# Shared stages and query stage: weights in column pieces in order of use, residual rows resident, expert rows added first

**Profile.** One profiled execution on the slowest core, in us unless ns is written; L12 is line 12 of the kernel. 1 busy time (PEld: TensorE's weight loads), 2 busy tenths in 40 slices (PEclk: granted clock), 3 DMA queues, 4 the chain that ended last, 5 costly groups with the idle time before them and its releaser, 6 DMA issues. The chain is left out here.

```text
span 2457.4 us, 34829 instructions
## 1 busy us (share of the span) xinstructions
PE 2017.6 (82%) x12066; PEld 1804.4 (73%) x12066; DVE 1258.1 (51%) x2845; ACT 984.9 (40%) x1847; POOL 385.0 (16%) x454
## 2 busy tenths in 40 slices
PE   4554599439995999999999999275999999869966
PEld 3443599326775989989889898175999999758855
DVE  4554355368863555455455565233666666422333
ACT  4543466135453443333333333021666666421110
POOL 0224333222200001011010010101212121101230
PEclk9777799769997999999999999587999999979988
DMA  4443366545534212221220310234667776453361
GB/s 148 128 129 89 108 185 181 146 139 159 180 127 150 102 72 55 68 73 33 86 71 32 79 50 21 80 119 147 212 227 247 229 245 231 145 163 95 107 166 59
DMA packets 153526, 312.27 MB, mean 127 GB/s; under 512 B 36806, under 2 KB 51302, under 8 KB 153392
## 3 DMA queue, kind: packets, MB, share of 16 engines
q1 hardware_dynamic: 108312, 223.87, 27.8%
q0 software_dynamic: 35040, 59.24, 9.5%
q10 hardware_dynamic: 10040, 27.39, 3.5%
HBM read 210.63 MB, written 99.62 MB: 126 GB/s over the span
## 5 line engine op out<-in xcount | busy, mean ns | idle before, releaser
L77 PE MATMUL ex_gu<-ex_x_hi,ex_w_hi 128*128 128x256 f32 x744 | 211.0, 284 | 3.8 <-issue 3.8
L79 PE MATMUL ex_gu<-ex_x_hi,ex_w_lo 128*128 128x256 f32 x744 | 211.1, 284 | 0.0
L78 PE MATMUL ex_gu<-ex_x_lo,ex_w_hi 128*128 128x256 f32 x744 | 210.3, 283 | 0.0
L1683 ACT ACTIVATE q_ex<-q_qp,q_minus 128x376 f32<-128x376 f32 x128 | 73.3, 573 | 336.9 <-PE q_qp L79 336.9
L1756 DVE SCALAR_TENSOR_TENSOR q_sq<-q_qp,q_more,q_ex 128x376 f32<-128x376 f32 x128 | 77.8, 608 | 248.9 <-ACT q_ex L1686 248.2
L77 PE MATMUL q_qp<-q_x_hi,q_wq_hi 128*128 128x376 f32 x512 | 172.2, 336 | 23.2 <-DVE q_wq_lo L1749 23.2
L78 PE MATMUL q_qp<-q_x_lo,q_wq_hi 128*128 128x376 f32 x512 | 172.1, 336 | 0.0
L79 PE MATMUL q_qp<-q_x_hi,q_wq_lo 128*128 128x376 f32 x512 | 171.9, 336 | 0.0
L77 PE MATMUL q_wp<-q_wo_hi,q_a_hi 128*125 128x512 f32 x384 | 164.3, 428 | 0.0
L78 PE MATMUL q_wp<-q_wo_lo,q_a_hi 128*125 128x512 f32 x384 | 153.9, 401 | 0.0
L79 PE MATMUL q_wp<-q_wo_hi,q_a_lo 128*125 128x512 f32 x384 | 153.3, 399 | 0.0
(11 more groups left out here) (402 smaller groups left out, 5919.4 us busy)
## 6 DMA issues: line engine op xcount, KB each, us to landing
ex_w_raw<-ffn_w SPq DMA_DIRECT2D x31, 1408.0 KB
ex_w_raw<-ffn_w SPq DMA_DIRECT2D x31, 512.0 KB
y<-ex_y ACTq DMA_DIRECT2D x31, 512.0 KB
tok_y<-te_y SPq DMA_DIRECT2D x27, 512.0 KB
tr_xn<-x SPq DMA_DIRECT2D x8, 937.5 KB
tok_xn<-tr_xn SPq DMA_DIRECT2D x8, 937.5 KB
xT_hi<-kv_x_hi SPq DMA_DIRECT2D x8, 752.0 KB, 6.1
xT_lo<-kv_x_lo SPq DMA_DIRECT2D x8, 752.0 KB, 12.7
```

The costliest lines, as they stand in the source:

```text
L77: eng.matmul(out, w_hi, x_hi, start=first, stop=False)
L78: eng.matmul(out, w_hi, x_lo, start=False, stop=False)
L79: return eng.matmul(out, w_lo, x_hi, start=False, stop=last)
L1683: a.activation(ex[:, z, :], qp[:, z, 0:BN], ACT.Relu, bias=minus[:, h:h + 1], scale=-1.0).then_inc(neg_done, 1)
```

**Timings so far.**

| What | us |
|---|---|
| median of 3 runs (2455.29 to 2455.66) | 2455.43 |
| the profiled execution: its own time / its span | 2459.07 / 2457.4 |
| TensorE busy, VectorE, ScalarE | 2017.6, 1258.1, 984.9 |
| query stage: first weight load issued at | 756.96 |
| "fa": first weight load issued at / first matmul at | 1591.05 / 1604.9 |
| "fb": first weight load issued at / first matmul at | 2142.75 / 2160.94 |
| "fb": TensorE waiting for split hidden values, 3 times (longest 12.4) | 17.6 |

**Reference program.**

```python
q = hidden_states @ Wq.T + bq                       # 16 heads of 128
sq = elu_plus_one(q)                                # attention: sq @ kv / norm per head
return attn @ Wo.T                                  # h = h + attention
...
sgate = jax.nn.sigmoid(xf @ shgate_w)[:, None]
sh = jax.nn.silu(xf @ shw_gate) * (xf @ shw_up) @ shw_down      # 704 hidden
out = out + (sgate * sh)                            # out: two expert rows a token, weighted
# h = h + out
```

**Change tried.** In all three stages the weights are laid out in memory so that one load brings all contraction rows of a few columns: 256 columns of Wq (two heads), 256 rows of Wo, one hidden chunk of the shared weights. The first activations are issued after the first piece. In the shared stages the second weight comes chunk by chunk on the sync engine's queue, the accumulator is read at chunk 0 of the next sequence (before: chunk 1), the residual rows of every sequence have their own buffer, expert rows are added into them at chunks 1 to 3 ahead of the shared part, the two early sequences' rows go with sequences 3 and 4, and a sequence is stored tile by tile after the shared part's add.

```diff
@@ attend_phase
-    QH, OH = PIECE // HD, PIECE // D
-    START = [("q", 0, k) for k in range(KT)]
-    LATER = [("o", 0), ("o", 1), ("q", 1, 0), ("q", 1, 1), ("o", 2), ("q", 1, 2), ("q", 1, 3)] + \
-        [("o", i) for i in range(3, NH // OH)]
-    PIECES = START + LATER
+    QW = 2 * HD
+    NPIECE = NH // 2
+    PIECES = [("q", 0), ("q", 1), ("o", 0)] + [(kind, c + lag) for c in range(1, NPIECE) for kind, lag in (("q", 1), ("o", 0))
+                                               if c + lag < NPIECE]
+    START = 1
...
-        wq_hi = sb("wq_hi", [P, KT, NH * HD], F32R)
-        wq_lo = sb("wq_lo", [P, KT, NH * HD], F32R)
+        wq_hi = sb("wq_hi", [P, NPIECE, KT, QW], F32R)
+        wq_lo = sb("wq_lo", [P, NPIECE, KT, QW], F32R)
...
         def piece(i):
 
-            kind, c, *k = PIECES[i]
+            kind, c = PIECES[i]
+            at = slice(c * PIECE, (c + 1) * PIECE)
             if kind == "q":
-                cols = slice(c * PIECE, (c + 1) * PIECE)
-                return wq[k[0] * P:(k[0] + 1) * P, cols], raw[:, i % RING, :], wq_hi[:, k[0], cols], wq_lo[:, k[0], cols]
-            hs = slice(c * OH, (c + 1) * OH)
-            return wo_v[:, hs, :], raw[:, i % RING, :].rearrange("p (h n) -> p h n", n=D), wo_hi[:, hs, :], \
-                wo_lo[:, hs, :]
+                return wq[:, at], raw[:, i % RING, :], wq_hi[:, c].rearrange("p k n -> p (k n)"), \
+                    wq_lo[:, c].rearrange("p k n -> p (k n)")
+            return wo[:, at], raw[:, i % RING, :], wo_hi[:, 2 * c:2 * c + 2, :].rearrange("p h n -> p (h n)"), \
+                wo_lo[:, 2 * c:2 * c + 2, :].rearrange("p h n -> p (h n)")
...
             for i in range(len(PIECES)):
-                if i == 3:
+                if i == 1:
                     load_x(0)
                 if i >= RING:
                     sp.wait_ge(wlo_done, i - RING + 1)
...
-                if b == 0 and h % QH == 0:
-                    pe.wait_ge(wlo_done, PIECES.index(("q", h // QH, KT - 1)) + 1)
-                hd = slice(h * HD, (h + 1) * HD)
+                if b == 0 and h % 2 == 0:
+                    pe.wait_ge(wlo_done, PIECES.index(("q", h // 2)) + 1)
...
                 for k in range(KT):
-                    mm = three(pe, qp[:, z, 0:BN], wq_hi[:, k, hd], wq_lo[:, k, hd], x_hi[:, b % 2, k, :],
+                    mm = three(pe, qp[:, z, 0:BN], wq_hi[:, h // 2, k, hd], wq_lo[:, h // 2, k, hd], x_hi[:, b % 2, k, :],
...
-                if b == 0 and h % OH == 0:
-                    pe.wait_ge(wlo_done, PIECES.index(("o", h // OH)) + 1)
+                if b == 0 and h % 2 == 0:
+                    pe.wait_ge(wlo_done, PIECES.index(("o", h // 2)) + 1)
...
-            for i in range(len(START)):
+            for i in range(START):
                 split(i)
...
-                if n < len(LATER):
-                    split(len(START) + n)
+                if START + n < len(PIECES):
+                    split(START + n)
@@ shared_phase
-    PARTS = (slice(0, 6 * P), slice(6 * P, 2 * w2.shape[0]))
+    RW = 3
     R = 4
     join = y_d is not None
-    ORDER = list(seqs[:3]) + [u for u in range(B) if u not in seqs] + list(seqs[3:]) if join else list(seqs)
+    WIDE = [2 * P] * (CH - 1) + [P]
+    AT = [sum(WIDE[:c]) * KT for c in range(CH + 1)]
+    NS = len(seqs)
+    REST = [u for u in range(B) if u not in seqs] if join else []
+    GROUPS = [[u] + (REST[m - 1:m] if m else []) for m, u in enumerate(seqs)]
+    ORDER = [u for group in GROUPS for u in group]
+    DONE = [[ORDER.index(u) for u in group] for group in GROUPS]
+    NO = len(ORDER)
+
+    to = dst if join else h_d
...
-        base = sb("base", [TP, 3, BT, D])
+        base = sb("base", [TP, NO, BT, D])
...
-            def load_base(m):
-                if m >= 3:
-                    sp.wait_ge(stored[m % 3], 16 * (m // 3))
-                sp.dma_start(base[:, m % 3], rows(h_d, ORDER[m])).then_inc(base_in[m % 3], 16)
-
-            def store(m):
-                sp.wait_ge(out_done if join else acc_done, (m + 1) * BT)
-                sp.dma_start(rows(dst if join else h_d, ORDER[m]), base[:, m % 3]).then_inc(stored[m % 3], 16)
-
-            for i in range(NW):
-                if i >= 3:
-                    sp.wait_ge(wlo_done, i - 2)
-                cols = PARTS[i // KT]
-                sp.dma_start(raw[:, i % 3, 0:cols.stop - cols.start],
-                             w1[i % KT * P:(i % KT + 1) * P, cols]).then_inc(w_in[i % 3], 16)
-                if i == 2:
-                    load_x(0)
-                if i == 4:
-                    load_base(0)
+            def load_base(o):
+                sp.dma_start(base[:, o], rows(h_d, ORDER[o])).then_inc(base_in[o], 16)
+
+            def load_w1(c):
+                if c >= RW:
+                    sp.wait_ge(wlo_done, c - RW + 1)
+                sp.dma_start(raw[:, c % RW, 0:AT[c + 1] - AT[c]], w1[:, AT[c]:AT[c + 1]]).then_inc(w_in[c % RW], 16)
+
+            def load_w2(c):
+                ps = part(c)
+                sp.dma_start(w2_raw[ps, c, :], w2[c * P:c * P + ps.stop - ps.start, :]).then_inc(w2_in[c], 16)
+
+            def store(o):
+                u = ORDER[o]
+                if u in seqs:
+                    m = seqs.index(u)
+                    for t in range(BT):
+                        sp.wait_ge(acc_done, m * BT + t + 1)
+                        i = u * BT + t
+                        sp.dma_start(to[i * TP:(i + 1) * TP, :], base[:, o, t, :]).then_inc(stored, 16)
+                else:
+                    sp.wait_ge(y2_done, (o + 1) * BT)
+                    sp.dma_start(rows(to, u), base[:, o]).then_inc(stored, 16)
+
+            load_w1(0)
+            load_x(0)
+            load_w1(1)
+            load_w2(0)
+            load_w1(2)
+            load_w2(1)
+            load_base(0)
+            for c in range(3, CH):
+                load_w1(c)
+                load_w2(c - 1)
+            load_w2(CH - 1)
             load_x(1)
-            for m in range(1, min(3, len(ORDER))):
-                load_base(m)
+            for o in DONE[1]:
+                load_base(o)
             for m in range(1, NS + 1):
                 if m + 1 < NS:
                     load_x(m + 1)
-                for o in ended(m - 1):
+                    for o in DONE[m + 1]:
+                        load_base(o)
+                for o in DONE[m - 1]:
                     store(o)
-                    if o + 3 < len(ORDER):
-                        load_base(o + 3)
-            for z in range(3):
-                count = len([m for m in range(len(ORDER)) if m % 3 == z])
-                if count:
-                    sp.wait_ge(stored[z], 16 * count)
+            sp.wait_ge(stored, 16 * (BT * NS + NO - NS))
...
-                            pool.wait_ge(out_done, i - R + 1)
+                            pool.wait_ge(y2_done, i - R + 1)
...
+                if m == 0:
+                    pe.wait_ge(wlo_done, c + 1)
...
-                    cols = slice((2 * c + half) * P, (2 * c + half + 1) * P)
                     for k in range(KT):
-                        if m == 0 and half == 0 and c in (0, 3):
-                            pe.wait_ge(wlo_done, (c // 3) * KT + k + 1)
-                        mm = three(pe, gu[:, n % 2, half, 0:BN], w1_hi[:, k, cols], w1_lo[:, k, cols],
+                        cols = slice(AT[c] + k * WIDE[c] + half * P, AT[c] + k * WIDE[c] + (half + 1) * P)
+                        mm = three(pe, gu[:, n % 2, half, 0:BN], w1_hi[:, cols], w1_lo[:, cols],
                                    x_hi[:, m % 2, k, :], x_lo[:, m % 2, k, :], k == 0, k == KT - 1)
...
-            act.dma_start(w2_raw[:, 0:CH - 1, :], w2[0:(CH - 1) * P, :].rearrange("(c p) n -> p c n", p=P))\
-                .then_inc(w2_in, 16)
-            act.dma_start(w2_raw[HALF:P, CH - 1, :], w2[(CH - 1) * P:, :]).then_inc(w2_in, 16)
...
-            def split(i):
-                cols = PARTS[i // KT]
-                act.wait_ge(w_in[i % 3], 16 * (i // 3 + 1))
-                a.activation(w1_hi[:, i % KT, cols], raw[:, i % 3, 0:cols.stop - cols.start],
+            def split(c):
+                act.wait_ge(w_in[c % RW], 16 * (c // RW + 1))
+                a.activation(w1_hi[:, AT[c]:AT[c + 1]], raw[:, c % RW, 0:AT[c + 1] - AT[c]],
                              ACT.Copy).then_inc(whi_done, 1)
 
             def split2(c):
-                act.wait_ge(w2_in, 32)
+                act.wait_ge(w2_in[c], 16)
                 a.activation(w2_hi[part(c), c, :], w2_raw[part(c), c, :], ACT.Copy).then_inc(w2hi_done, 1)
 
-            for i in range(KT):
-                split(i)
+            for c in range(2):
+                split(c)
             for n in range(NS * CH):
...
-                if 2 * n < KT:
-                    split(KT + 2 * n)
-                    split(KT + 2 * n + 1)
+                if n + 2 < CH:
+                    split(n + 2)
                 if n < CH:
                     split2(n)
...
```

(128 more changed lines are left out.)

**Predicted.** TensorE was taken to bound all three changed stages once running, so the gain is its waits and late starts: 6 + 5 + 8 + 12 + 17 + 3 + 30 + 6 + 2 = 89 us less, so 2366 us, range 2345 to 2388.

**After the run.** The kernel now needs 3.2% less time.

The changed kernel takes 2376.06 us (median of 4 runs, 2375.04 to 2381.01) against 2455.55 us: ratio 0.968, 95% interval 0.9664 to 0.9697, 79.5 us less. The profiled execution took 2375.04 us, its span is 2373.4 us.

A forecast was written before the change was run, and what follows sets the result against it.

The forecast's parts named there:

- Starts of the stages: Start of the query, first shared and last stages: 0.5 MB fetched before the first matmul saves 6, 5 and 8 us.
- The first sequence of the last stage: Last stage's first sequence: weight pieces in order of use cut 17.6 us of waiting for split hidden values to 5, saving 12.
- The accumulator: Boundary between sequences: reading it one chunk earlier removes five waits of 16.5 us, saving 17 us, and 3 in first shared stage.
- Expert rows and the end: Last stage: resident rows and spread gathers save 30 of 33 us; fewer final adds and tiled stores save 6.
- 10 in all for the first shared stage: First shared stage: 5 us at its start, 3 at the sequence boundary and 2 at its end.
- The feared way to slower: Gathers of all 24 tiles in VectorE's order cost 88 us; with shared DMA denying 31, 2485 us; chance of slower 0.03.
- its terms: Last stage's loop: 17 us from the accumulator read earlier and 30 us from the expert rows.

**Why the prediction was right, and where one term missed.**

**The main cause.** The change makes the kernel 79.5 us faster, and 50.9 of them lie in the loop of the last shared stage, from the second sequence on: TensorE is now busy 173.98 of 175.00 us there. With the old weight pieces put back alone, this loop takes 172.1 us as well, so the residual and expert rows and the accumulator's read won all of it. Two things did it. With the accumulator read one chunk later again, TensorE waits for it five times, 3.0 us each, and the loop takes 22.4 us more (194.5 against 172.1). The other 28.5 us go back to the three sequences' worth of expert rows that the kernel before added in one place: the two sequences around it took 110.9 us, where two take about 81 with the late read. About half of that was the sync engine's ordered queue: moving only the activations' loads to another queue in the old kernel took 13.9 us off the stage. The rest goes with VectorE standing on gathers, 17.4 us of waits in that run; this part is argued from the trace and has no run of its own. Which of two things removed those waits, the rows resident from the start or the spreading over chunks, was not tried separately.

**Starts of the stages** (forecast 6, 5 and 8 us). The query stage gained 6.4. In the last stage the first matmul comes 8.5 us after the first load's issue instead of 18.2, 9.7 gained. With the old weight pieces put back alone, the kernel was about 16 us slower (8.1, 4.4 and 6.9 by stage of the profiled execution), where these terms and the next one forecast 31.

**The first sequence of the last stage** (forecast: the 17.6 us of waiting for split hidden values fall to 5, 12 us gained). This step failed: 14.1 us of waiting stood there afterwards, and start and first sequence together gained 7.4 us where 20 were forecast, so the first sequence itself became 2.3 us longer. Two things were wrong in it. Of the 17.6 us only 12.4 lay in the first sequence; the other 5.2 came later. And the step took the waits for a matter of the order of the weight splits and put no price on the loads' own time. The DMA engines were full in the first 36 us of this stage both before and after (shares 0.98 and 1.00, at 261 and 257 GB/s). In the changed kernel the fourth weight piece, issued at 2128.17, arrived so late that it was split only at 2158.53. Beside it ran eight gathers and the first residual rows. With these held back, the loads ran on at 364 to 442 GB/s where all queues together had fallen to between 168 and 305, the waits fell to 7.5 us in all (at most 3.1 each) and the second sequence began 16.5 us earlier. The stage kept 8.8 us of them, since rows that now came late made the next two sequences longer (41.0 and 38.1 us instead of 35.7). The order had a part in it still: the split of the fourth piece stood ahead of that of the second chunk's hidden values, whose product was ready at 2142.85. Putting it behind was not tried; TensorE needs that piece one step later in any case, for the fourth chunk.

The Trainium skill, "DMA: Bandwidth & Descriptors", section "Queues, rings and completion order", says that each DMA engine takes turns between the queues that have work, a packet at a time. The trace shows both queues served in those 36 us, the gathers' with 27.2% of the engines' time and the loads' with 72.7%; in which order they took turns is not shown. So a gather issued after a weight load still takes engine time beside it.

**The accumulator** (read one chunk earlier; forecast 17 us). Right in kind, a little small: with the late read back, the last stage was 21.3 us longer, since each 3.0 us wait also made the matmuls behind it slow, 0.43 us instead of 0.23. The granted clock over one such sequence was 0.96; over one of the changed kernel it is 1.00, the upper of TensorE's two levels (2.4 GHz). The Trainium skill, "TensorE: Matmul & The Clock Gate", section "Wait — 56ns, not 53.3ns?", gives 426.7 and 215.7 ns between starts for 512 columns at 1.2 and 2.4 GHz; the trace's 0.43 us is the first of these, and its 0.23 us lies 0.01 us above the second.

**Expert rows and the end** (forecast 30 us for the expert rows, 6 for the end, and 10 in all for the first shared stage). Measured: 28.5, 5.1 and 9.4, the first of these as what the loop gained less what the accumulator's read is worth.

**The feared way to slower** was that VectorE waits on gathers inside the chunks, 88 us of it at 3.7 us a tile. That price put down to gathers all 33 us that the two long sequences cost too much, though a wait of TensorE for activations, 17.4 us, lay among them; VectorE's own waits for gathers from their start on made 12.1 us. In the changed kernel it waited 2.5 us in all for them, two times: here a ring of four tiles, refilled while six chunks run, was enough with at most two tiles a chunk.

**The sum.** Forecast were 89 us less, measured 79.5: the 12.6 us missing in the start and first sequence of the last stage are more than the difference, and the loop behind it gave 3.9 more than its terms (50.9 for 47). That the loop's larger gain covered part of the miss was luck.

**What to carry to other kernels.**

Read each stage's loop from its own window: 110.9 us for two sequences beside 38.9 for one told more than the shares of the span. Put loads that a matmul waits for on a queue in which no store stands before them, and read an accumulator before the next chunk needs it. Before a wait is put down to the order of work, look whether the DMA engines are full in that stretch; here it was fetching some of the bytes later that shortened the wait. Once the first load is small, look at everything else that is issued in the same microseconds; what is not needed yet, here gathers and residual rows, is worth holding back, but only so far that it doesn't arrive late.

**What the runs showed of the hardware.**

With gathers and residual rows held back, weight and activation loads ran at 364 to 442 GB/s in slices 4 to 14 of the last stage's first 36 us (0.9 us each). With both in flight, the total of all queues was 168 to 305 GB/s in slices 9 to 32, at a DMA share of 1.00 over the stretch. So the mixture did not only share the rate, it moved fewer bytes in the same busy time. It does not take the gathers: with gathers and residual rows held back, there is a stretch (2142 to 2147 us) in which the residual rows and the next activations run and no packet of the gathers' queue does (packets, MB, share of the engines' time).

```profile
DMA packets 344, 1.20 MB, mean 240 GB/s; under 512 B 11, under 2 KB 11, under 8 KB 344
q1 hardware_dynamic: 344, 1.20, 98.9%
```

That is 240 GB/s at 98.9% of the engines' time. How far the gathers alone lower the rate was not tried, and why either does stays open.
